# Values of a second attention layer stored head of three first and loaded straight into their blocks, with two tiles of relative products moved ahead of the keys

## The chip, the cores and the metric

The kernel runs on one core of a Trainium2 chip. It is written by hand for the five engines: TensorE (PE), VectorE (DVE), ScalarE (ACT), GpSimd (POOL) and SyncE (SP), each with its own instruction stream; they meet only at semaphores. The metric is the device time of one execution in microseconds (us). The kernel before took 413.98 us, the median of three runs (413.89, 413.98 and 415.14).

## The reference

Sixteen images of 96 x 96 pixels are cut into patches of 16 x 16, so 36 tokens an image and 576 in all, with 192 channels. Two layers follow, each an attention and a mixture of experts. The attention of the second layer is the one that is changed:

```
h = tok(x)                                            # patches @ W + b + pos_emb
h = h + L0_attn(layernorm(h))                         # 3 heads of 64
h = h + L0_ffn(layernorm(h))                          # 1 of 8 experts a token
h = h + L1_attn(layernorm(h)); h = h + L1_ffn(layernorm(h))   # 2 groups x 2 of 32 experts a token

def L1_attn(x):                                       # 12 heads of 16, S = 36
    Q, K, V = x @ Wq + bq, x @ Wk + bk, x @ Wv + bv   # split into heads
    rel = rel_emb[clip(q - k, -32, 32) + 32]
    scores = (einsum('bhqd,bhkd->bhqk', Q, K) + einsum('bhqd,qkd->bhqk', Q, rel)) / sqrt(16)
    ctx = softmax(scores) @ V
    return ctx @ Wo + bo
```

## The kernel before

Everything but the experts' weights stays in on-chip memory. The 576 tokens fill five tiles of 128 rows (NT = 5, the last one half full). The kernel is one straight program: tokens, norm(0), attention(0), norm(1), experts(0), norm(2), attention(1), norm(3), experts(1). Each engine's order is the order in which its function is written, and nothing reorders it; PE, ACT, DVE and POOL run their streams in order, and each waits at a semaphore until the partner has reached a count. SP issues nearly all transfers, in order too, so a transfer that waits holds back all that stand behind it on SP. "x16" beside a 32-bit matrix product in the trace's rows counts two records for each product of the program.

attention(1), the place of the change, goes like this before:

- PE turns normed rows x into values (five tiles, 10 products), then queries (8 products of 288 columns), then keys (8 more). DVE adds the bias to the value rows (`vrow`, L901), ACT evicts the queries into `qT` (L714).
- SP stores `vrow` to a DRAM table (L436), waits until it is there, and loads it three times into `vload` (L445), once for each 36 of 108 partitions. Heads are taken in four groups of three; partition block r of a value block may hold only head r of each group. So a masking multiplication (`mask_values`, L403) writes `vblk` from `vload` and a 0/1 pattern, once on POOL for the images 8 to 15, once on DVE for the images 0 to 7, and `value_sums` (L394) puts three indicator columns beside each group of 48, which give the softmax's sums. A group is 51 columns wide.
- The term with the relative distance is one product for each tile and half of the channels: queries of a tile times the 6 x 71 table of reversed embeddings (`emb_rev`), 426 columns. There are ten. They alternate between PSUM banks 4 and 5, so each waits for ACT's eviction two before it (L726). After each two, ACT issues the store of the tile's 128 x 852 rows to DRAM (L729, `reltab`). SP then loads them back, one transfer an image, with a row pitch one short, which turns distances into key positions (L548, `rel`). Image b needs the tile in which its last token lies: images 0 to 2 tile 0, 3 to 6 tile 1, 7 to 9 tile 2, 10 to 13 tile 3, 14 and 15 tile 4.
- The keys of the images 0 to 7 are masked into head slots by DVE from PSUM (L909, 12 instructions); those of the images 8 to 15 are evicted by ACT (L719) and masked by POOL (L670).
- The softmax loop has eight units u of two images. On PE stand, in this order: scores(u), a few products with zeros that only keep the engine busy (`keep_warm`; 12 after scores(1), 2 ahead of each turn, 1 ahead of each context), turn_probs(u-1) (L1382), context(u-2), turn_context(u-3) (L1423), and after some units an output projection. On DVE a unit is: add `rel` to the scores (L932), which waits for the loads of four images at a time (`s_rel[u // 2]`), maximum (L940), subtraction (L941), then the normalisation of unit u-2. ACT takes the exponential (L744) and evicts the turned probabilities (L750). DVE's masking of the values stands behind the subtraction of unit 0.

A row of the trace that says L1272 is any product made through the helper `mm`; the operands tell which: `wq`, `wk` for queries and keys, `emb_rev` for the relative products, `kblk,qT` for scores, `vblk,probT` for contexts, `zero_bf` for the ones that keep PE busy.

## Time and profile before

| | us |
|---|---|
| median of the runs | 413.98 |
| the profiled execution's own time | 416.9 |
| its span (first to last instruction) | 415.1 |
| PE busy in the span | 361.9 (87%) |
| DVE busy | 190.2 (46%) |
| ACT busy | 133.8 (32%) |
| POOL busy | 96.1 (23%) |

PE has work in most of the span, and the chain of work that ended last is 69% PE. The page's forty slices are 10.4 us each. PE is at 9 tenths nearly everywhere in the experts' stages and falls in four places: the start (slice 1), the steps that list the experts' jobs (7 and 8, 21 and 22), and the slice from 166 to 176 us, the 17th:

```profile
## 2 busy tenths in 40 slices
PE   4989788169999989689983499999999999999985
POOL 5300000033332025500002214323333233323300
PEclk9999999659999999969997589999999999999999
```

The second line is POOL's busy share, and the third the clock that was granted to PE, in tenths of its full 2.4 GHz; a slice with a 5 ran at 1.2 GHz. One digit is six in the slice that begins at 176 us, just behind the slice in which PE stood still. Both lie in attention(1), which runs from 149 to 206 us.

### The profile page before, as it was taken

Reading aid. Unit: us, or ns where it says so; the run is one execution under the profiler, and the core shown is the slowest. Engines: PE = TensorE matmul, PEld = TensorE weight load, DVE = VectorE, ACT = ScalarE, POOL = GpSimd, SP = SyncE. Lnnn points to the kernel's source line nnn. Section 1 sums busy time; section 2 is a strip of 40 time slices with the busy share of each in tenths; the row PEclk is TensorE's granted clock in tenths of the full one; section 3 lists DMA queues with packets and bytes.
Section 4 is the critical chain, followed back from the end, with each engine's and each line's share of the span. In section 5 each row is a group of like instructions: output and inputs, shape, how many; then the busy total and the mean of one; then the engine's idle time right before and its main releaser. Section 6 shows DMA issues by size and latency. Waiting matters only on the chain.

```text
span 415.1 us, 8953 instructions
## 1 busy us (share of the span) xinstructions
PE 361.9 (87%) x2873; PEld 237.4 (57%) x2884; DVE 190.2 (46%) x663; ACT 133.8 (32%) x301; POOL 96.1 (23%) x115
## 2 busy tenths in 40 slices
PE   4989788169999989689983499999999999999985
PEld 4866555026666665246652356666666656666664
DVE  5316366633324435177668614433343334333355
ACT  1045413014333224324432024333343334333320
POOL 5300000033332025500002214323333233323300
PEclk9999999659999999969997589999999999999999
DMA  8613985317368227881810035886697895997994
GB/s 267 185 49 86 253 240 193 114 31 188 92 153 234 65 66 162 230 219 54 224 54 17 27 84 147 223 243 178 184 247 189 221 251 158 248 265 178 240 268 117
DMA packets 64803, 68.93 MB, mean 166 GB/s; under 512 B 16269, under 2 KB 53423, under 8 KB 64652
## 3 DMA queue, kind: packets, MB, share of 16 engines
q1 hardware_dynamic: 59052, 59.11, 53.7%
q0 software_dynamic: 3312, 6.68, 5.6%
q10 hardware_dynamic: 2416, 2.85, 2.2%
q8 instruction: 13, 0.21, 0.2%
q14 instruction: 10, 0.08, 0.1%
HBM read 109.75 MB, written 10.33 MB: 289 GB/s over the span
## 4 chain that ended last, share of the span: by engine, by line
PE 69%; DVE 11%; DMA 9%; issue 3%; ACT 3%; DVEq 1%; SPq 1%; POOL 1%; ACTq 1%; POOLq 0%
PE ps L1272 58%; PE ps L1529 5%; PE ps L1509 3%; DMA w<-in_L_ffn_W 2%; DMA early<-parts 2%; DMA reltab<-early 2%; DMA parts<-yw,into 2%; PE ps L1305 1%; ACT xT L699 1%; DMA rel<-reltab 1%; PE ps L1423 1%; DVEq L365 1%; PE ps L1382 1%; DMA xg<-rows,idx 1%; POOL rel L582 1%
## 5 line engine op out<-in xcount | busy, mean ns | idle before, releaser
L1272 PE MATMUL ps<-kblk,xgT 96*64 96x384 f32 (+1 forms) x576 | 105.2, 508 | 3.3 <-DVE xgT L1156 2.0
L1272 PE MATMUL ps<-w,hid 128*64 128x192 f32 x864 | 76.8, 326 | 1.2 <-ACT hid L798 0.7
L1272 PEld LDWEIGHTS ps<-w,hid 128*64 128x64 f32 x864 | 61.8, 137 | 20.8 <-issue 12.3
L1272 PEld LDWEIGHTS ps<-kblk,xgT 96*64 96x64 f32 (+1 forms) x576 | 39.5, 141 | 46.6 <-issue 44.7
L793 ACT ACTIVATE act_rows<-ps 128x384 f32<-128x384 f32 x72 | 35.3, 490 | 73.0 <-PE ps L1272 73.0
L633 POOL DMA_INDIRECT parts<-yw,into x31 | 31.6, 1019 | 109.5 <-DVE idx L1147 106.0
L1140 DVE TENSOR_TENSOR sel<-pos,table 128x320 bf16 x80 | 36.2, 492 | 38.7 <-issue 38.6
L626 POOL DMA_INDIRECT xg<-rows,idx x38 | 38.8, 1021 | 47.5 <-DVE idx L1147 38.4
L787 ACT ACTIVATE xgT<-ps 96x256 f32<-96x256 f32 x36 | 13.7, 380 | 81.6 <-PE ps L1509 81.6
L1272 PE MATMUL ps<-zero_bf 128*128 128x512 bf16 x146 | 36.3, 384 | 1.1 <-issue 0.5
L1188 DVE CAST into<-hold 128x1 uint32<-128x1 f32 x34 | 5.2, 154 | 66.2 <-PE ps L1272 66.2
L798 ACT ACTIVATE hid<-ps 128x384 f32<-128x384 f32 x72 | 31.5, 488 | 5.8 <-PE ps L1529 5.8
L1529 PE MATMUL ps<-table,act_rows 128*128 128x128 f32 x216 | 29.8, 274 | 0.0
L1529 PEld LDWEIGHTS ps<-table,act_rows 128*128 128x128 f32 x216 | 24.6, 141 | 0.8 <-issue 0.6
L1272 PEld LDWEIGHTS ps<-zero_bf 128*128 128x128 bf16 x157 | 14.8, 100 | 16.8 <-issue 3.1
L1272 PE MATMUL ps<-info,sel 128*128 128x2 bf16 x190 | 10.2, 164 | 10.0 <-DVE sel L1140 7.5
L1272 PE MATMUL ps<-early 128*128 128x192 f32 x60 | 12.5, 379 | 5.4 <-POOL rel L582 5.4
L1272 PEld LDWEIGHTS ps<-info,sel 128*128 128x128 bf16 x190 | 10.0, 98 | 11.3 <-DVE sel L1140 7.1
L1168 DVE COPY hold<-xg 64x2 f32 x72 | 11.8, 163 | 10.3 <-DVE yw L1189 7.3
L1509 PE MATMUL ps<-table,xg 128*96 128x128 f32 x72 | 15.7, 301 | 0.4 <-DMA xg<-rows,idx 0.4
L1272 PEld LDWEIGHTS ps<-early 128*128 128x128 f32 x60 | 12.2, 228 | 5.4 <-issue 5.4
L1156 DVE COPY xgT<-table 32x64 f32 x56 | 9.1, 199 | 13.3 <-PE ps L1272 8.8
(209 smaller groups left out, 406.7 us busy)
## 6 DMA issues: line engine op xcount, KB each, us to landing
w<-in_L_ffn_W SPq DMA_DIRECT2D x60, 576.0 KB
kblk<-in_L_ffn_W SPq DMA_DIRECT2D x60, 576.0 KB
kblk<-in_L_ffn_wi SPq DMA_DIRECT2D x20, 576.0 KB
w<-in_L_ffn_wo SPq DMA_DIRECT2D x20, 576.0 KB
reltab<-early ACTq DMA_DIRECT2D x5, 426.0 KB, 5.6
parts<-rel SPq DMA_DIRECT2D x2, 960.0 KB, 6.1
early<-in_patchesT SPq DMA_DIRECT2D x6, 288.0 KB, 3.7
vload<-values SPq DMA_DIRECT2D x3, 432.0 KB
```

What stands on the lines that cost most here:

```text
L626: pool.indirect_dma_start(xg[l][s][:], None, rows_dram[l], bass.IndirectOffsetOnAxis(idx[:, s:s + 1], 0)).then_inc(s_gat[l][s], 16)
L633: pool.indirect_dma_start(part_dram[l], bass.IndirectOffsetOnAxis(into[:, s:s + 1], 0), yw[:, s, :], None, bounds_check=CHOICES[l] * NP - ...
L787: act.activation(xgT[0:CP, s], ps[0:CP, 6, 256 * s:256 * s + 256].rearrange("p (c n) -> p c n", c=CC), ACT.Identity).then_inc(s_xg[l], 1)
L793: act.activation(act_rows[:, 384 * b:384 * b + 384], ps[:, b, 0:384], ACT.Gelu if l else ACT.Relu).then_inc(s_hd[l], 1)
L798: act.activation(hid[:, 3 * b:3 * b + 3, :].rearrange("p m n -> p (m n)"), ps[:, 2 + b, 0:384], ACT.Identity).then_inc(s_ht[l], 1)
L1140: ins = dve.tensor_tensor(sel[:, s, :, UNIT * u:UNIT * u + UNIT], view(mine, [[32, NT], [0, UNIT]]), view(slots, [[0, NT], [1, UNIT]]), AL ...
L1156: ins = dve.tensor_copy(xgT[CP:128, s, 1, UNIT * u:UNIT * u + UNIT], view(table[CP:128, bass.ds(e + (WHERE["ident"][0] + CP), 1)], [[0, UN ...
L1168: ins = dve.tensor_copy(hold[mine, s, :], xg[l][s][mine, bass.ds(e * 2 + D, 2)])
L1188: dve.tensor_copy(into[:, s:s + 1], hold[:, s, 1:2])
L1272: return pe.matmul(o, a, b, start=start, stop=stop, skip_group_check=True)
L1509: ins = pe.transpose(ps[0:CP, 6, o:o + 128], xg[l][s][:, CP * c:CP * c + CP], ident)
L1529: ins = pe.transpose(ps[:, 2 + b, 128 * m:128 * m + 128], act_rows[:, 384 * b + 128 * m:384 * b + 128 * m + 128], ident)
```

## The change

Value rows. DVE now writes `vrow` with the channels permuted: head r of the three in a group comes first, so the columns 64 r to 64 r + 63 hold head r of all four groups. The DRAM table then has 64 adjacent columns for each r, and SP loads only these into partition block r of `vblk`, 256 bytes a token and 144 KB a transfer, where it was 768 bytes and 432 KB. `vload` and both masking multiplications are gone.

Value blocks. A block is now 256 columns wide: three times 64 for the heads, 64 for the sums. POOL fills all of `vblk` with zeros and writes the indicator columns once, while layer 0 is under way, behind the last context product of attention(0) and ahead of layer 0's expert weights. SP waits for that (`value_blocks_blank`) before its loads.

Context products. A group's operand is read from the block as four runs of 16 columns, 64 columns apart, so 64 columns where it was 51 adjacent ones; the result lies 64 columns apart in PSUM, and the DVE views follow.

Relative products. Tiles 0 and 1 (four products) move ahead of the key projections on PE, and their evictions and stores ahead of the two key evictions on ACT. Tiles 2 to 4 stay behind the keys.

```diff
+VB = D + 64
-        vload = sb("vload", [TR, NI, D])
-        vblk = sb("vblk", [TR, NI * (D + 12)])
+        vblk = sb("vblk", [TR, NI * VB])
-        def mask_values(eng, half, done):
...
 # SP, values(l)
                 sp.wait_ge(s_vst[l], 16)
+                if l:
+                    sp.wait_ge(s_vv[1], 1)
...
-                        by_image = bass.AP(value_dram[1], 0, [[D, L], [L * D, NI], [1, D]])
-                        sp.dma_start(vload[r * L:(r + 1) * L], by_image).then_inc(s_vld[1], 16)
+                        by_place = bass.AP(value_dram[1], n * r, [[D, L], [L * D, NI], [1, n]])
+                        sp.dma_start(view(vblk[r * L:(r + 1) * L, 0:1], [[VB, NI], [1, n]], n * r), by_place).then_inc(s_vld[1], 16)
 # POOL, ahead of weights(0)
             pool.wait_ge(s_table, 16)
+            pool.wait_ge(s_cp[0], U[0])
+            pool.memset(vblk[:], 0.0).then_inc(s_pad, 1)
+            pool.wait_ge(s_pad, 18)
+            pool.tensor_copy(view(vblk[:, 0:1], [[VB, NI], [16, 4], [1, 3]], D),
+                             view(cst("triple", TR), [[0, NI], [0, 4], [1, 3]])).then_inc(s_vv[1], 1)
...
-            mask_values(pool, 1, s_vp)
 # ACT: the key evictions move behind tiles 0 and 1
-                    for co in range(CC):
-                        act.wait_ge(s_kp, 4 + 3 + co)
...
                     for t in range(NT):
+                        if t == 2:
+                            for co in range(CC):
+                                act.wait_ge(s_kp, 4 + 3 + co)
...
 # DVE
-                        dve.tensor_tensor(vrow[:, t, :], ps[:, 4 + t % 2, 0:D], bv[:], ALU.add).then_inc(s_vtr, 1)
+                        by_group = [[48, 4], [16, 3], [1, 16]]
+                        dve.tensor_tensor(view(vrow[:, t, 0:1], [[16, 4], [64, 3], [1, 16]]), view(ps[:, 4 + t % 2, 0:1], by_group),
+                                          view(bv[:, 0:1], by_group), ALU.add).then_inc(s_vtr, 1)
...
-                    if u == 0 and l:
-                        mask_values(dve, 0, s_vv)
 # PE
+                def relative(t):
+                    for c in range(CC):
+                        r = CC * t + c
+                        if r >= 2:
+                            pe.wait_ge(s_rs, r - 1)
+                        mm(ps[:, 4 + c, 0:6 * W_REL], qT[:, c, t * 128:(t + 1) * 128],
+                           emb_rev[:].rearrange("p h w -> p (h w)")).then_inc(s_rp, 1)
...
+                if l:
+                    pe.wait_ge(s_q[1], 3)
+                    pe.wait_ge(s_pad, 5)
+                    pe.wait_ge(s_vtr, NT + NT)
+                    relative(0)
+                    relative(1)
...
-                    pe.wait_ge(s_q[l], 4)
...
+                    pe.wait_ge(s_q[1], 4)
+                    for t in range(2, NT):
+                        relative(t)
...
                             if l:
-                                ins = mm(ps[64 * i:64 * i + 64, 4 + u % 2, wide * g:wide * (g + 1)], p, vblk[:, at + wide * g:at + wide * (g + 1)])
+                                at = VB * (2 * u + i) + 16 * g
+                                ins = mm(ps[64 * i:64 * i + 64, 4 + u % 2, 64 * g:64 * g + 64], p, view(vblk[:, 0:1], [[64, 4], [1, 16]], at))
```

PE's instructions in attention(1), from the query projections to the first context, as they stand in the program before (`emb_rev` are the relative products, `zero_bf` the products that keep PE busy, `table,prob` turns the probabilities):

```order
L1272 MATMUL ps<-xT,wq 96x288 x8
L1272 MATMUL ps<-xT,wk 96x288 x8
L1272 MATMUL ps<-emb_rev,qT 128x426 x10
L1272 MATMUL ps<-kblk,qT 36x216 x8
L1272 MATMUL ps<-zero_bf 128x512 x14
L1382 MATMUL ps<-table,prob 108x128 x4
L1272 MATMUL ps<-kblk,qT 36x216 x4
L1272 MATMUL ps<-zero_bf 128x512 x2
L1382 MATMUL ps<-table,prob 108x128 x4
L1272 MATMUL ps<-zero_bf 128x512
L1272 MATMUL ps<-vblk,probT 64x51 x8
```

and after the change:

```order
L1262 MATMUL ps<-xT,wq 96x288 x8
L1262 MATMUL ps<-emb_rev,qT 128x426 x4
L1262 MATMUL ps<-xT,wk 96x288 x8
L1262 MATMUL ps<-emb_rev,qT 128x426 x6
L1262 MATMUL ps<-kblk,qT 36x216 x8
L1262 MATMUL ps<-zero_bf 128x512 x14
L1380 MATMUL ps<-table,prob 108x128 x4
L1262 MATMUL ps<-kblk,qT 36x216 x4
L1262 MATMUL ps<-zero_bf 128x512 x2
L1380 MATMUL ps<-table,prob 108x128 x4
L1262 MATMUL ps<-zero_bf 128x512
L1262 MATMUL ps<-vblk,probT 64x64 x8
```

Four of the ten relative products stand ahead of the keys, and a context product is 64 columns wide; everything else is as it was, in number and order.

ACT's instructions at the same place before, from the evictions of the queries on (`early` is the on-chip buffer of the relative rows, `reltab` their table in DRAM, `hid` the buffer for the keys of the images 8 to 15):

```order
L714 ACTIVATE qT<-ps,bq 96x288 [waits queries_in_psum] x3
L719 ACTIVATE hid<-ps,bk 96x288 [waits keys_in_psum] x2
L726 ACTIVATE early<-ps 128x426 [waits rel_in_psum] x2
L729 DMA reltab<-early 128x852 [waits rel_rows_ready]
L726 ACTIVATE early<-ps 128x426 [waits rel_in_psum] x2
L729 DMA reltab<-early 128x852 [waits rel_rows_ready]
L726 ACTIVATE early<-ps 128x426 [waits rel_in_psum] x2
L729 DMA reltab<-early 128x852 [waits rel_rows_ready]
```

and after the change:

```order
L704 ACTIVATE qT<-ps,bq 96x288 [waits queries_in_psum] x3
L716 ACTIVATE early<-ps 128x426 [waits rel_in_psum] x2
L719 DMA reltab<-early 128x852 [waits rel_rows_ready]
L716 ACTIVATE early<-ps 128x426 [waits rel_in_psum] x2
L719 DMA reltab<-early 128x852 [waits rel_rows_ready]
L711 ACTIVATE hid<-ps,bk 96x288 [waits keys_in_psum] x2
L716 ACTIVATE early<-ps 128x426 [waits rel_in_psum] x2
L719 DMA reltab<-early 128x852 [waits rel_rows_ready]
```

Two tiles of evictions with their stores have passed the two key evictions.

## Rows read from the trace of the kernel before

**Rows 1.** Waits, 155 to 206 us: who for whom, us in total, times, longest.
```profile
DVE score L932 <- DMA rel<-reltab: 11.2, 1, 11.2
```
**Rows 2.** Timeline, 152 to 178 us: start, us, engine, line, op, out<-in, [idle before <-releaser].
```profile
152.52 4.04 PE L1272 MATMUL ps<-xT,wq 96*96 96x288 f32 x16
155.63 0.50 ACT L714 ACTIVATE qT<-ps,bq 96x288 f32<-96x288 f32 x1 [0.47 <-PE ps L1272]
156.19 1.35 SPq L445 DMA_DIRECT2D vload<-values  x3
...
156.40 4.04 PE L1272 MATMUL ps<-xT,wk 96*96 96x288 f32 x16
160.28 8.10 PE L1272 MATMUL ps<-emb_rev,qT 96*128 96x426 f32 x20
...
161.20 0.53 ACT L726 ACTIVATE early<-ps 128x426 f32<-128x426 f32 x1 [0.22 <-PE ps L1272]
161.91 0.53 ACT L726 ACTIVATE early<-ps 128x426 f32<-128x426 f32 x1 [0.19 <-PE ps L1272]
162.47 0.35 ACTq L729 DMA_DIRECT2D reltab<-early  x1
...
168.31 1.66 PE L1272 MATMUL ps<-kblk,qT 96*36 96x216 f32 x16
...
170.13 2.97 PE L1272 MATMUL ps<-zero_bf 128*128 128x512 bf16 x13 [0.16 <-issue]
174.69 0.61 DVE L932 TENSOR_TENSOR score<-ps,rel 128x432 f32<-128x432 f32 x1 [11.20 <-DMA rel<-reltab]
176.62 1.75 DVE L403 TENSOR_TENSOR vblk<-vload,table 108x1536 f32<-108x1536 f32 x1
...
177.23 0.67 PE L1382 MATMUL ps<-table,prob 128*108 128x128 f32 x4 [4.14 <-ACT prob L744]
```
**Rows 3.** Chain that ended last, same place: start us, us, what.
```profile
170.83 3.77 DMA rel<-reltab
```
**Rows 4.** Windows: stretch, length, busy PE PEld DVE ACT POOL, PEclk, DMA share, GB/s.
```profile
178.00:184.00 6.00, 5.64 (x37) 2.77 (x37) 4.37 (x9) 2.10 (x4) 0.00 (x0) 0.50 0.79 190
```
**Rows 5.** Timeline, 185 to 190 us: one unit of the softmax loop.
```profile
185.12 0.60 PE L1382 MATMUL ps<-table,prob 128*108 128x128 f32 x4
...
186.83 0.93 PE L1272 MATMUL ps<-kblk,qT 96*36 96x216 f32 x8
...
187.80 0.61 DVE L932 TENSOR_TENSOR score<-ps,rel 128x432 f32<-128x432 f32 x1 [0.58 <-PE ps L1272]
...
188.88 0.68 PE L1272 MATMUL ps<-vblk,probT 108*64 108x51 f32 x16
...
189.48 0.42 PE L1423 MATMUL ps<-table,ctxr 128*96 128x128 f32 x2
...
189.83 0.93 PE L1272 MATMUL ps<-kblk,qT 96*36 96x216 f32 x8
```
**Rows 6.** Timeline, 45 to 48 us: a context of layer 0, 195 columns.
```profile
45.65 1.54 PE L1272 MATMUL ps<-vblk,probT 108*64 108x195 f32 x16 [1.52 <-DVE ctxr L959]
```
**Rows 7.** Tile reltab: transfers from issue to landing.
```profile
DMA to landing us min/median/max: 4.3/5.6/6.9
```
**Rows 8.** Windows: the value loads of layer 0, then those of layer 1.
```profile
32.00:35.00 3.00, 3.00 (x14) 1.96 (x12) 1.93 (x5) 1.55 (x4) 0.00 (x0) 1.00 0.77 142
158.00:163.00 5.00, 5.00 (x19) 2.68 (x17) 5.00 (x12) 2.18 (x5) 2.91 (x5) 1.00 0.84 171
```
**Rows 9.** Groups of POOL by form, 0 to 60 us.
```profile
L582 POOL MEMSET rel<- 128x3456 f32 x1 | 3.0, 2987 | 0.1
```
**Rows 10.** DVE's keys of layer 1 by form: duration ns min/median/max, first and last start.
```profile
L909 DVE TENSOR_SCALAR kblk<-ps,bk,table x12: 565/566/573, 157.6 to 162.9; 96x288 f32<-96x288 f32 x12
```
**Rows 11.** Windows at the start of experts(1).
```profile
238.00:242.00 4.00, 3.86 (x12) 1.65 (x14) 1.10 (x7) 0.49 (x1) 0.94 (x1) 0.50 0.19 56
242.00:243.00 1.00, 1.00 (x6) 0.27 (x2) 0.00 (x0) 0.00 (x0) 0.00 (x0) 0.71 0.00 0
```

More of the change, by code:

```diff
@@ L240, in vit_tower @@
         njobs = sb("njobs", [1, 1], I32)
-        combT = vload[0:32].rearrange("p i n -> p (i n)")[:, 0:NP]
+        combT = vblk[0:32, 0:NP]
         b1all = sb("b1all", [128, 32, MC])
@@ L299, in vit_tower @@
         s_decay = sem("decay_loaded")
-        s_q, s_kv, s_ka, s_vp, s_vv, s_sp, s_sr, s_sh, s_ex, s_ptp, s_pt, s_cp, s_cn = [
+        s_q, s_kv, s_ka, s_vv, s_sp, s_sr, s_sh, s_ex, s_ptp, s_pt, s_cp, s_cn = [
             [sem(f"{n}{l}") for l in range(2)] for n in (
                 "queries_ready", "keys_by_vector", "keys_by_scalar",
-                "values_masked_pool", "values_masked", "scores_in_psum", "scores_read", "scores_shifted",
+                "value_blocks_blank", "scores_in_psum", "scores_read", "scores_shifted",
                 "exp_ready", "probsT_in_psum", "probsT_ready", "context_in_psum",
@@ L383, in load_part, with value_sums @@
             eng.dma_start(parts[LAST:, k, 0:NT - 1], part_dram[l][at + NT * LAST:at + TOK].rearrange("(p t) n -> p t n", t=NT - 1)).then_inc(s_parts[k], 16)
-        def value_block(l, b):
-            groups = 4 if l else 1
-            return b * (D + 3 * groups), groups, D // groups
-        def value_sums(eng, l, half):
-            at, groups, n = value_block(l, half * NI // 2)
-            wide = n + 3
-            return eng.tensor_copy(view(vblk[:, 0:1], [[groups * wide, NI // 2], [wide, groups], [1, 3]], at + n),
-                                   view(cst("triple", TR), [[0, NI // 2], [0, groups], [1, 3]]))
-        def mask_values(eng, half, done):
-            value_sums(eng, 1, half)
-            eng.wait_ge(s_vld[1], 16 * 3)
-            at, groups, n = value_block(1, half * NI // 2)
-            wide = n + 3
-            eng.tensor_tensor(view(vblk[:, 0:1], [[groups * wide, NI // 2], [wide, groups], [1, n]], at),
-                              view(vload[:], [[D, NI // 2], [n, groups], [1, n]], half * NI // 2 * D),
-                              view(cst("vhead1", TR), [[0, NI // 2], [n, groups], [1, n]]), ALU.mult).then_inc(done[1], 1)
+        def value_sums(eng, half):
+            return eng.tensor_copy(view(vblk[:, 0:1], [[D + 3, NI // 2], [1, 3]], half * NI // 2 * (D + 3) + D),
+                                   view(cst("triple", TR), [[0, NI // 2], [1, 3]]))
         block = ctx.enter_context(nc.Block())
@@ L716, in attention @@
                 if l:
-                    for co in range(CC):
-                        act.wait_ge(s_kp, 4 + 3 + co)
-                        act.activation(keys_half[:, co], ps[0:CP, KEY_BANK[2 * co + 1], 0:HALF], ACT.Identity,
-                                       bias=bk[:, co:co + 1]).then_inc(s_ka[1], 1)
                     for t in range(NT):
+                        if t == 2:
+                            for co in range(CC):
+                                act.wait_ge(s_kp, 4 + 3 + co)
+                                act.activation(keys_half[:, co], ps[0:CP, KEY_BANK[2 * co + 1], 0:HALF], ACT.Identity,
+                                               bias=bk[:, co:co + 1]).then_inc(s_ka[1], 1)
                         for c in range(CC):
@@ L911, in attention @@
                 if l == 0:
-                    value_sums(dve, 0, 0)
-                    value_sums(dve, 0, 1).then_inc(s_vv[0], 1)
+                    value_sums(dve, 0)
+                    value_sums(dve, 1).then_inc(s_vv[0], 1)
                     dve.wait_ge(s_decay, 32)
@@ L1337, in attention @@
                 if l:
-                    pe.wait_ge(s_q[l], 4)
-                    pe.wait_ge(s_pad, 5)
-                    pe.wait_ge(s_vtr, NT * l + NT)
-                    for r in range(CC * NT):
-                        t, c = r // CC, r % CC
-                        if r >= 2:
-                            pe.wait_ge(s_rs, r - 1)
-                        mm(ps[:, 4 + r % 2, 0:6 * W_REL], qT[:, c, t * 128:(t + 1) * 128],
-                           emb_rev[:].rearrange("p h w -> p (h w)")).then_inc(s_rp, 1)
+                    pe.wait_ge(s_q[1], 4)
+                    for t in range(2, NT):
+                        relative(t)
                 def scores(u):
@@ L1389, in context @@
                         pe.wait_ge(s_vv[l], 1)
-                        if l == 0:
-                            pe.wait_ge(s_vld[0], 16 * 3)
-                    if u == nu // 2 and l:
-                        pe.wait_ge(s_vp[1], 1)
+                        pe.wait_ge(s_vld[l], 16 * 3)
                     if l and u >= 2:
```

9 lines of the change are left out of this document (5 added, 4 removed).

## The prediction

> **What bounds the kernel now.** I read first the page's slices of PE: outside the experts' stages it stands still in few places, and one of them, from 166 to 176 us, lies in attention(1), just where the change works. Then the waits of that stretch: the longest on anything that leads back to PE is DVE's first addition of the relative term, 11.2 us for the loads of `rel` [rows 1]. The timeline gives the order of events [rows 2]. PE does queries (152.52), keys (156.40), ten relative products (160.28 to 168.3), the scores of units 0 and 1 (168.31) and 14 zero products (170.13, 2.97 us, so to 173.10). Then it stands still until 177.23, 4.13 us, because the first probabilities are not there. The chain says why: the first store of relative rows is issued at 162.47 [rows 2], the stores take up to 6.9 us to land [rows 7], SP's loads begin at 169.35, the load of image 3, issued at 170.83, takes 3.77 us [rows 3], and DVE starts at 174.69 [rows 2]. So a DMA round trip sets the end here, not PE's work.
>
> After this gap PE is not at its pace either. Its clock is 0.50 from 178 to 184 us, the lower level of 1.2 GHz [rows 4], after the 4 us in which it had nothing to do, and DVE spends 1.75 us on the value mask between units 0 and 1 [rows 2]. Later the loop has a steady unit of 3.00 us (186.83 to 189.83), and PE's instructions follow one another in it [rows 5].
>
> **The change part by part.** The profiled execution took 416.9 us with a span of 415.1; the median of the runs is 413.98, 2.9 lower. I take the difference off the median, as it lies in one stage of 57 us.
>
> *Relative products of tiles 0 and 1 ahead of the keys.* PE's work between 156.4 and 168.3 keeps its number of instructions, so its end stays at about 168.3. What moves is the store. Products 0 and 1 need three query evictions; the third ends at 156.13 [rows 2], before PE ends the queries. From the first relative product to the first store is 162.47 - 160.28 = 2.19 us; from 156.4 that gives 158.6, and the second store comes about 1.6 us later (ten products in 8.10 us are 1.62 a tile), 160.2. Both are 3.9 us earlier. A store lands in 4.3 to 6.9 us, median 5.6 [rows 7]: store 1 by 164.5 to 167.1, median 165.8. The load of image 3 then takes 3.8 us [rows 3]: `rel` for units 0 and 1 is there between 168.3 and 170.9. Scores(0) are half of the 1.66 us from 168.31, so ready by 169.2. DVE starts unit 0 between 169.2 and 170.9 instead of 174.69. From there to the first turn it is 177.23 - 174.69 = 2.54 us, so the probabilities are ready at 171.7 to 173.4. But PE has the 14 zero products in its stream until 173.10 first. So the turn starts at 173.1: the gap of 4.13 us goes, and nothing more, because the zero products now end last. Term 1: -4.1 us.
>
> The keys come 3.2 us later (two tiles of 1.62 us ahead of them). DVE's keys ended at 163.5 [rows 2] and end at 166.7, still before 168.3. ACT's key evictions move later by about as much, and POOL's masking of the keys with them, to some 171; scores(4) need it at about 179. Both are covered, by the last six relative products and by the first four units.
>
> *No stall, no low clock, no mask.* From the turn at 177.23 to scores(4) at 186.83 are 9.60 us before. The same instructions at the pace of the later units: a turn 0.60, a unit without its context turn (3.00 less 189.83 - 189.48 = 0.35) 2.65, a whole unit 3.00 [rows 5], together 6.25. Term 2: -3.35 us. It takes the clock to stay at 2.4 GHz, which it did in all of this stage as long as PE had work, and unit 1 on DVE to follow unit 0 at once, which it can, since the 1.75 us of masking are gone. Unit 2 needs the loads up to image 7, which stand behind store 2. That store is issued at about 165.8 as before (the six products behind the keys end where the ten ended). With 4.3 to 5.6 us it lands at 170.1 to 171.4, and the load of image 7 by 173.9 to 175.2. DVE wants it at 173.7 + 1.0 = 174.7. So there is little slack; at the upper end, 6.9 us, it is 1.8 us late.
>
> *Wider contexts.* 64 columns instead of 51, eight units, all on PE's stream. Bounds: nothing, if the weight loads between these short products already set their pace; or the rate of the query projections, 4.04 us for 8 x 288 columns, 1.75 ns a column: 8 x 13 x 1.75 = 0.18 us a unit, 1.5 us in all. Between them lie the nearest rows, which have the same form of 8 products on two halves of the array: 195 columns 1.54 us [rows 6], 51 columns 0.68 us [rows 5], so 0.86 / 144 = 6.0 ns a column, 0.08 us a unit. Term 3: +0.6 us.
>
> *Value loads and stores.* 0.44 MB instead of 1.33 MB. Layer 0 loads blocks of the same size in 256-byte pieces: three microseconds at 142 GB/s hold all of it, while the 768-byte pieces of layer 1 moved at 171 GB/s in a stretch that they shared with other transfers [rows 8]. So the new loads, issued at 156.2 [rows 2], are in by about 160.3 and no longer take bandwidth from the stores of relative rows. I count nothing for it beyond term 1; it is a reason to trust the middle of the landing times. The contexts wait for these loads only at 175. SP's new wait is for something done at about 51 us; behind it are queued the loads and all of `rel`, and it costs nothing.
>
> *POOL's fill of `vblk`.* 4096 columns at 2987 / 3456 ns each [rows 9] are 3.5 us, after the last context of layer 0 at 47.2 [rows 6]; POOL's slices on the page read 0 from 21 to 83 us. At worst, if it held up DVE's group sums for all its time, +3.5 us; but DVE's twelve key instructions, half of which ran beside POOL's masking of keys, all took 565 to 573 ns [rows 10]. Nothing. DVE's permuted bias addition: the same 192 columns, nothing; at twice its time PE's value projections would end some 1 us later.
>
> Sum: -4.1 - 3.35 + 0.6 = -6.9 us. On the profiled execution 416.9 - 6.9 = 410.0; on the median **407.1 us**.
>
> *The clock in experts(1).* Before it stood at 0.50 from 238 to 242 us and rose in the next microsecond [rows 11], some 4.7 us after the experts' first product. All of this moves up by 7 us. If the rise comes 2.5 us earlier or later with respect to the work, that is up to 1.3 us either way, for half speed. No term, but part of the range.
>
> **The rivals.**
> A, late loads: the table's stores and loads stay near the slow end (6.9 us). Then unit 0 starts at 170.9 and unit 2 waits 1.8 us, so 408.9. For it: one store took 6.9 us [rows 7], and the DMA engines now have stores, value loads and loads of `rel` in one stretch. Against it: 0.9 MB less to move. The Trainium skill (DMA: Bandwidth & Descriptors, Specifications) says that pieces below 512 bytes don't reach the line rate; the trace shows 142 GB/s for them beside 171 [rows 8], which agrees in direction. By that rule alone, at half rate, the value load would end 2.6 us later than I say, still near the first store's start.
>
> B, strided operand: the context product now reads runs of 16 columns 256 bytes apart. If PE reads them at half rate, a unit has 128 columns' worth: 8 x 77 x 6.0 ns = 3.7 us instead of 0.6, 410.2. For it: no product of the trace reads its moving operand so. Against: a run is 64 bytes long. The Trainium skill (Advanced Engine Details and Errata, Memory Cachelines) says that SBUF is read at full rate as long as accesses fall in the same 16-byte line; by that a run of 16 four-byte values costs nothing and the sum stays, while its sentence that any broken pattern slows matmuls is on PSUM, where these results are still adjacent in 64s. No run here shows it yet.
>
> C, slower: the same place, but each column group costs so much that the context becomes the longest piece of a unit. It must eat terms 1 and 2, 7.5 us over eight units, 0.93 us each, so a context of 1.6 us, which is the 1.54 us of 195 columns [rows 6]. That is the point from which the change loses. At 2 us a context, 1.32 us more a unit and 10.6 in all, it is 417.1.
>
> D, nothing: the early stores land no earlier, since the value loads ahead of them hold the engines, or the loads for unit 2 do; the gap merely moves from unit 0 to unit 2, and the low clock with it. 413 to 414.
>
> **How the numbers follow.** The forecast, 0.65: 405.2 to 409.3 with term 3 at its bounds and the clock's 1.3 us. A 0.14, B 0.09, C 0.04, D 0.04, and 0.04 for a gain beyond 8.5 us, by a clock that does not fall in the listing of the jobs. The range, 404.9 to 410.4, leaves out C, D, part of B and most of the last, 0.17 in all. A measurement tells a change from none at about 0.3%, 1.2 us. Faster 0.92, same 0.04, slower 0.04.
>
> **What would show it.** Step 1: the first `reltab` store at 158.6, DVE's first score before 171, no idle time of PE ahead of the first turn, and that turn at 173.1, right behind the zero products. Step 2: PEclk 1.00 from 173 to 200 us, and scores(4) within 6.3 to 6.5 us of the first turn. Step 3: a context of 0.7 to 0.8 us and a unit of 3.05 to 3.1. Attention's last product ends near 199.4 instead of 206.3. It would be wrong if PE stands still ahead of unit 2 (A, D) or if a context takes over 1 us (B, C).

## The result, and the profile after the change

| | before | after |
|---|---|---|
| median of four runs each, measured together | 414.56 | 409.80 |
| lowest to highest | 413.89 to 415.31 | 408.33 to 412.03 |
| the profiled execution's own time | 416.9 | 410.7 |
| its span | 415.1 | 408.9 |

The ratio is 0.9856, with a 95% interval of 0.9819 to 0.9894, and 0.9836 (0.9801 to 0.9872) when both kernels were measured once more. The forecast, 407.1 of 413.98, is a ratio of 0.9834. By these ratios the change makes the kernel 6 to 7 us faster. The two medians of the table, of four runs each, are 4.8 us apart (0.9885, inside the first interval).

The page of the changed kernel, its forty slices of 10.2 us each (PE's busy tenths, POOL's, and the clock granted to PE), and its row for the stores of relative rows:

```profile
## 2 busy tenths in 40 slices
PE   4989789159999989999874499999999999999994
POOL 5300300030432020700002313332333223322300
PEclk9999999557999999999995599999999999999999
...
reltab<-early ACTq DMA_DIRECT2D x5, 426.0 KB, 3.6
```

The six that stood in PE's line where the first turn is waited for is a nine, and the six in the clock's line of that place is gone too. The last row names each store's size and its median time to landing: 3.6 us, where it was 5.6 [rows 7]; the smallest and the largest of the five are

```profile
DMA to landing us min/median/max: 3.3/3.6/4.4
```

The timeline of the changed kernel's attention(1), with the columns of [rows 2]:

```profile
158.27 3.19 PE L1262 MATMUL ps<-emb_rev,qT 96*128 96x426 f32 x8
159.21 1.35 SPq L431 DMA_DIRECT2D vblk<-values  x3
...
160.45 0.35 ACTq L719 DMA_DIRECT2D reltab<-early  x1
...
164.89 11.04 SPq L534 DMA_DIRECT2D rel<-reltab  x16
...
169.94 1.66 PE L1262 MATMUL ps<-kblk,qT 96*36 96x216 f32 x16
...
170.91 0.61 DVE L924 TENSOR_TENSOR score<-ps,rel 128x432 f32<-128x432 f32 x1 [2.53 <-PE ps L1262]
...
171.53 3.20 PE L1262 MATMUL ps<-zero_bf 128*128 128x512 bf16 x14
...
173.01 0.56 ACT L734 ACTIVATE prob<-score 128x432 f32<-128x432 f32 x1 [0.53 <-DVE score L933]
...
174.56 0.60 PE L1380 MATMUL ps<-table,prob 128*108 128x128 f32 x4
...
180.65 0.93 PE L1262 MATMUL ps<-kblk,qT 96*36 96x216 f32 x8
...
182.70 0.69 PE L1262 MATMUL ps<-vblk,probT 108*64 108x64 f32 x16
...
183.31 0.42 PE L1419 MATMUL ps<-table,ctxr 128*96 128x128 f32 x2
...
183.67 0.93 PE L1262 MATMUL ps<-kblk,qT 96*36 96x216 f32 x8
```

Three things are to be seen. DVE's first addition now waits for PE's scores and no longer for the loads, so the round trip through DRAM is off the path. The first turn (L1380, 174.56) carries no bracket: it stands right behind the zero products. And the next unit takes 3.02 us (180.65 to 183.67). The clock behind the turn, in the columns of [rows 4]:

```profile
178.00:184.00 6.00, 6.00 (x70) 3.56 (x66) 5.07 (x12) 2.71 (x6) 0.00 (x0) 1.00 1.05 331
```

1.00 where it was 0.50: PE works at 2.4 GHz and does 70 records instead of 37 in these 6 us.

Both profiles stage by stage. "wv1" is the start of attention(1)'s value projections; the first turn and scores(4) are counted from there.

| us | before | after | difference |
|---|---|---|---|
| start of the span to experts(0)'s first product | 88.33 | 88.02 | -0.3 |
| from there to wv1 | 60.63 | 62.81 | +2.2 |
| wv1 to the first turn | 28.27 | 23.73 | -4.5 |
| first turn to scores(4) | 9.60 | 6.09 | -3.5 |
| scores(4) to the end of the last output product | 19.45 | 19.50 | 0.0 |
| from there to experts(1)'s first product | 31.87 | 31.83 | 0.0 |
| experts(1) to the end of the span | 176.96 | 176.92 | 0.0 |

So attention(1) takes 49.3 us instead of 57.3, 8.0 less, and 2.2 of it seem to be lost ahead of it, in experts(0). These windows are the changed kernel's, at the start of experts(0) (length, busy time of the five engines, clock, DMA share, GB/s):

```profile
92.00:94.00 2.00, 2.00 (x9) 0.81 (x6) 0.00 (x0) 0.49 (x1) 0.00 (x0) 0.50 0.00 0
94.00:96.00 2.00, 2.00 (x13) 1.54 (x14) 0.22 (x1) 1.36 (x3) 0.00 (x0) 0.50 0.36 58
96.00:98.00 2.00, 2.00 (x12) 0.89 (x10) 0.99 (x2) 0.27 (x1) 0.94 (x1) 0.73 0.78 249
```

The kernel before had a clock of 0.90 from 92 to 94 us and 1.00 from there on. The experiments show that a late rise does not need the change: the second one below has the layer 0 of the kernel before, word for word, and rises late too:

```profile
92.00:94.00 2.00, 2.00 (x8) 0.71 (x6) 0.09 (x1) 0.49 (x1) 0.00 (x0) 0.50 0.20 53
94.00:96.00 2.00, 2.00 (x10) 1.16 (x7) 0.00 (x0) 0.87 (x2) 0.00 (x0) 0.50 0.00 0
96.00:98.00 2.00, 2.00 (x19) 1.26 (x19) 0.40 (x2) 0.87 (x2) 0.34 (x1) 0.97 0.61 147
```

Counted from experts(0)'s first product (88.02 us in the changed kernel, 89.52 in this one), the clock rises in the tenth microsecond there and in the seventh here, and the stretch to wv1 takes 62.8 and 61.7 us. So this run shows 1.1 of the 2.2 us to be independent of the change. One with the changed layer 0 (the last tile with its exponential first) has 1.00 from 92 us on, and reaches wv1 0.8 us before the kernel before does. Over twelve profiles the stretch takes 60.4 to 62.8 us.

### The profile page after: what moved, and what is told of

Same layout as the page of the kernel before. It is cut to its first block, busy times and chain, and to the rows that moved or that the text cites. A ratio compares the mean times of both kernels' runs of the same rounds, so it can differ in the third digit from the quotient of the medians.

```text
span 408.9 us, 8964 instructions
## 1 busy us (share of the span) xinstructions
PE 362.3 (89%) x2884; PEld 236.8 (58%) x2884; DVE 188.6 (46%) x661; ACT 134.0 (33%) x301; POOL 96.3 (24%) x115
## 4 chain that ended last, share of the span: by engine, by line
PE 74%; DVE 10%; DMA 6%; issue 2%; ACT 2%; SPq 2%; DVEq 1%; ACTq 1%; POOL 1%; POOLq 0%
PE ps L1262 62%; PE ps L1525 6%; PE ps L1505 3%; DMA early<-parts 2%; DMA parts<-yw,into 2%; DMA ctxr<-in_L_tok_b 2%; PE ps L1295 1%; PE ps L1419 1%; PE ps L1380 1%; ACT xT L689 1%; DVEq L365 1%; DMA xg<-rows,idx 1%; SPq L397 1%; SPq L396 1%; ACTq L683 1%
## 5 line engine op out<-in xcount | busy, mean ns | idle before, releaser
L1262 PE MATMUL ps<-kblk,xgT 96*64 96x384 f32 (+1 forms) x576 | 106.9, 515 | 2.5 <-DVE xgT L1146 2.0
L1262 PEld LDWEIGHTS ps<-w,hid 128*64 128x64 f32 x864 | 61.8, 137 | 20.3 <-issue 11.8
L612 POOL DMA_INDIRECT xg<-rows,idx x38 | 38.8, 1021 | 49.3 <-DVE idx L1137 40.2
L1262 PE MATMUL ps<-zero_bf 128*128 128x512 bf16 x157 | 39.3, 387 | 0.0
L1262 PE MATMUL ps<-early 128*128 128x192 f32 x60 | 11.4, 357 | 5.4 <-POOL rel L568 5.4
L1137 DVE TENSOR_SCALAR idx<-ps 128x1 uint32<-128x1 f32 x38 | 8.5, 224 | 12.6 <-PE ps L1262 11.6
L1262 PEld LDWEIGHTS ps<-early 128*128 128x128 f32 x60 | 11.2, 213 | 5.4 <-issue 5.4
```

Of the source, the lines that this page charges most:

```text
L612: pool.indirect_dma_start(xg[l][s][:], None, rows_dram[l], bass.IndirectOffsetOnAxis(idx[:, s:s + 1], 0)).then_inc(s_gat[l][s], 16)
L1137: dve.tensor_scalar(idx[:, s:s + 1], ps[:, 7, 8 * s:8 * s + 1], ps[:, 7, 8 * s + 1:8 * s + 2], None, ALU.add).then_inc(s_idx[l], 1)
L1262: return pe.matmul(o, a, b, start=start, stop=stop, skip_group_check=True)
```

## The experiments

Every run is read at the same places. The table has all of them; the medians are of six runs (of four for after, of twelve for "order only" and "extra bytes ahead", of one for "before again"). They come from several measurements, in which the median of the kernel before was 414.56 to 416.64, so rows are to be compared by their ratios.

| kernel | first turn after wv1 | end of attention after wv1 | store to landing, min/median/max | median | ratio to before |
|---|---|---|---|---|---|
| before | 28.27 | 57.31 | 4.3/5.6/6.9 | | |
| before again | 29.00 | 57.72 | 5.0/6.0/7.1 | 416.79 | |
| after | 23.73 | 49.32 | 3.3/3.6/4.4 | 409.80 | 0.9856 (0.9819 to 0.9894) |
| after again | 23.73 | 49.31 | 3.4/3.7/4.6 | 409.31 | 0.9836 (0.9801 to 0.9872) |
| values only | 25.10 | 50.72 | 2.7/3.6/4.3 | 411.43 | 0.9881 (0.9848 to 0.9913) |
| order only | 29.13 | 56.87 | 5.8/6.4/7.8 | 415.45 | 0.9986 (0.9960 to 1.0011) |
| extra bytes ahead | 28.69 | 55.83 | 5.7/6.5/7.5 | 416.81 | 1.0018 (0.9991 to 1.0046) |
| extra bytes behind | 23.75 | 49.33 | 3.3/3.5/4.4 | 409.24 | 0.9850 (0.9820 to 0.9880) |
| eight zero products | 22.87 | 48.45 | 3.0/3.7/4.3 | 408.20 | 0.9818 (0.9787 to 0.9850) |
| last tile behind | 22.49 | 48.12 | 3.0/3.4/4.4 | 407.18 | 0.9776 (0.9746 to 0.9807) |
| exponential first | 21.56 | 47.23 | 3.1/3.6/4.7 | 406.55 | 0.9795 (0.9758 to 0.9832) |
| POOL held back | 21.25 | 47.15 | 3.1/3.5/4.4 | 406.33 | 0.9777 (0.9753 to 0.9801) |

**Values only.** The changed kernel with all ten relative products behind the keys, on PE and ACT as before:

```diff
# ACT
                     for t in range(NT):
-                        if t == 2:
+                        if t == 0:
# PE
-                    pe.wait_ge(s_q[1], 3)
                     pe.wait_ge(s_pad, 5)
                     pe.wait_ge(s_vtr, NT + NT)
-                    relative(0)
-                    relative(1)
...
-                    for t in range(2, NT):
+                    for t in range(NT):
```

> The change without its second half: all ten relative products stay behind the keys. Times are counted from PE's first value projection of layer 1 (148.96 us before, 150.83 after); the first turn stands at +28.3 before and +23.7 after, scores(4) at +37.9 and +29.8. Theory 1 (the value load's 0.9 MB held up the stores of relative rows): the stores leave at +13.5 as before, but land in about 3.6 to 4.4 us as after instead of 5.6 to 6.9; the rel loads begin at about +17.9 instead of +20.4, DVE starts unit 0 at about +22.8 and the first turn stands at about +25.4. No mask, so from there to scores(4) 6.1 us if the clock stays at 1.00. Scores(4) at +31.5, total 6.2 us below before, ratio 0.985. Rival (bandwidth has no part in it, only the order on PE and ACT): landing times as before, the first turn at +28, only the mask and a little of the clock saved, 1.5 to 2 us below before, ratio 0.996.

Measured: 0.9881. Attention(1) is 6.6 us shorter than before, though the stores are issued as late as there. What answers in its chain of waits to [rows 3] (start, us, what) is

```profile
164.72 2.88 DMA reltab<-early
167.62 4.46 DMA rel<-reltab
```

7.36 us from the store of tile 1 to the end of the loads. The last piece of the value loads ends 11.2 us after wv1 here, before the first store is issued at 13.5; in the kernel before it ended at 18.1. The values by themselves carry five sixths of the gain in the stage.

**Order only.** The kernel before with `relative(0)`, `relative(1)` ahead of the keys and ACT's key evictions behind them, as in the diff of the change; value table, masks and `vload` stay as before.

> The kernel before with only the relative products of tiles 0 and 1 ahead of the keys; loads of 768 bytes and both masks stay. Theory 1: the first store leaves at +9.6 but shares the engines with 1.33 MB of value loads, lands in 5 to 7 us, the rel loads begin at +15.5 to +16.5, unit 0 starts by +21 to +22, so the first turn at +24 to +24.5; the mask between units 0 and 1 costs 1.8 us more ahead of the second turn. Scores(4) at +32 to +32.5, total some 5.5 us below before, ratio 0.987. Rival (the mask or the slow landing keeps most of the stall): unit 0 starts after +24, a gap of over 2 us stays on PE, the clock falls to 0.50 and the total is less than 3 us below before. If each half alone gives over 5 us and both together 8 us in this stage, the halves are worth less together than apart, because both pull at one gap.

Measured: 0.9986, no gain that can be told from none. The store goes out 9.63 us after wv1, as in the changed kernel (9.62), and not 13.51 as before. But the first turn comes at 29.13 instead of 28.27 (29.00 when the kernel before was profiled again). Its chain:

```profile
162.44 7.75 DMA reltab<-early
170.19 0.02 issue
170.21 7.50 DMA rel<-reltab
...
180.34 1.10 PE ps L1390 x4
```

15.27 us for what took 7.36 in the experiment before. And its timeline has the issue of the bulk load that stands in the way:

```profile
160.11 1.35 SPq L445 DMA_DIRECT2D vload<-values  x3
```

The 1.33 MB of values, issued at 160.11, move until 171.96 us, where the last of their 768-byte pieces ends. So the store of tile 1 (162.44 to 170.19) shared the DMA engines with them from its start to its end, and the loads of `rel` behind it for their first 1.8 us. The clock is 0.50 from 178 to 184 us, as in [rows 4]. The theory that the order carries term 1 falls here, and the rival holds. The halves give -6.6 and -0.4 in attention(1), together -8.0: the order is worth 1.4 us once the bytes are gone, and next to nothing with them.

One thing moves with the order that the edit does not name: SP issues its value loads 8.4 to 9.0 us after wv1 in the nine profiles with two tiles ahead of the keys, and 7.1 to 7.5 in the three without, because the store of the value rows, issued at 4.15 in all of them, lands later. Here it is 8.90, against 7.23 in the kernel before, so the bulk load ends later too, and part of what the order loses with the old bytes may come from that. No run shows why that store lands later.

**Eight zero products.** After the change the first turn waits for nothing but PE's own stream. Does filler set it?

```diff
                     if u == 1:
-                        keep_warm(3, WARM_SOFTMAX)
+                        keep_warm(3, 8 if l else WARM_SOFTMAX)
```

> The changed kernel with 8 instead of 12 zero products after scores(1), in layer 1 only. Theory (after the change the zero products end last ahead of the first turn): the exponential of unit 0 ended at 173.57, the turn started at 174.56; four products of 0.21 us less bring the turn 0.85 us forward, and the whole stage with it, ratio to the changed kernel 0.998. Rival (something else, the scores or the exponential, ends last): the turn stays where it is, PE is idle for 0.85 us, same time.

Measured: the turn 0.86 us earlier, the end of attention 0.87, the ratio 0.9818. As expected: the zero products were the limit. They aren't any longer, since PE's first weight load of the turn now waits 0.26 us for the exponential. The ratio alone could not be told from that of the changed kernel.

**Last tile behind.** Real work in place of filler: tile 4's relative products stand behind scores(1), where the twelve zero products were, and the load of ACT's exponential table stands ahead of their evictions.

```diff
-                    for t in range(2, NT):
+                    for t in range(2, NT - 1):
                         relative(t)
...
-                    if u == 1:
+                    if u == 1 and l:
+                        relative(NT - 1)
+                    elif u == 1:
                         keep_warm(3, WARM_SOFTMAX)
```

> The changed kernel with the relative products of tile 4 behind scores(1), in place of the 12 zero products of layer 1; ScalarE loads its table for exponentials ahead of tile 4's evictions. Theory (PE's own stream bounds this stage after the change): scores(0) come 1.6 us earlier, at about the end of DVE's keys, the first turn stands behind real work at about +21.3 instead of +23.7, and the stage is 2.4 us shorter than after the change, ratio to before 0.980. The last load of relative rows comes 1.7 us later, needed only by unit 6. Rival (the loads of images 0 to 3 end last once PE is out of the way): unit 0 starts no earlier than about +19.5 and the gain is under 1 us.

Measured: 0.9776, attention(1) 1.2 us shorter than after the change, but the turn at 22.49, more than a microsecond behind what was expected. The timeline says why:

```profile
169.13 1.03 DVE L936 TENSOR_TENSOR score<-score,top 128x432 f32<-128x432 f32 x1
...
171.15 0.56 ACT L737 ACTIVATE prob<-score 128x432 f32<-128x432 f32 x1 [0.42 <-ACT early L718]
...
171.76 0.65 PE L1383 MATMUL ps<-table,prob 128*108 128x128 f32 x4 [1.17 <-ACT prob L737]
```

The exponential waits for the eviction that now stands ahead of it on ACT, and DVE's subtraction takes 1.03 us, where it was 0.78 in the changed kernel and 0.61 before.

**Extra bytes ahead.** The changed kernel with two more loads, each of 0.44 MB in pieces of 768 bytes as `vload` had, between its value loads. They go into memory that holds nothing then; nobody reads them. SP waits for them ahead of the weights of experts(1).

```diff
+                        if r < 2:
+                            by_image = bass.AP(value_dram[1], 0, [[D, L], [L * D, NI], [1, D]])
+                            sp.dma_start(extra[r * L:(r + 1) * L], by_image).then_inc(s_extra, 16)
```

> The changed kernel with two more loads of 0.44 MB each in pieces of 768 bytes, queued among its value loads on SP, into memory that nobody reads before it is loaded anew: the bytes of before without the masks. Theory (bytes ahead of the relative rows set the stall; e2 had both changes of order and the old bytes and stalled as before): the stores of relative rows land in 5 to 7 us instead of 3.6, DVE starts unit 0 at about +26 after the first value projection instead of +20, the first turn stands at about +28 instead of +23.7, and the stage ends near +54 instead of +49.3; ratio to before 0.993 to 0.997. Rival (the masks were the cause, or SP's order): no more than 1 us longer than the changed kernel, stage +49.5 to +50.5.

Measured: 1.0018, all of the gain in time is gone. The stores need 6.5 us, as in "order only" (6.4), and the chain is

```profile
159.61 6.48 DMA reltab<-early
...
170.44 5.60 DMA rel<-reltab
...
178.67 1.10 PE ps L1386 x4
```

In attention(1) 1.5 us of the 8.0 are left, and the stage ends at 55.83 where 54 was expected. The interval of the ratio has room for 0.4 us of these 1.5; where the rest went is open. This kernel has PE's wait of 4.8 us and a clock of 0.72 from 178 to 184, but no mask.

**After and before again**, beside it, so that the three share their measurement.

> The changed kernel once more, for its time and for the clock in experts(0), where nothing was changed. Theory (the 2.2 us that its first trace lost from the first expert product of layer 0 to layer 1's first value projection, 62.8 us against 60.6, are scatter of the moment at which PE's clock rises again): attention(1) takes 49.3 us from the first value projection to the last output product to within 0.1, while that other stretch may be anything from 60.5 to 62.9; time 407 to 410. Rival (the filling of the value blocks or the moved code costs it): 62.8 again.

> The kernel before once more, for the same stretch of experts(0). Theory (scatter): anything from 60.5 to 62.9 us, and attention(1) 57.3 us to within 0.3. Rival (only kernels with the change lose there): 60.6 again.

Measured: the stage repeats to 0.01 us in the changed kernel (23.73, 49.31), and to 0.7 and 0.4 us in the one before, a little more than expected. From experts(0)'s first product to wv1 the changed kernel takes 61.81 us and the one before 60.70.

Over the twelve profiles the clock rises in that stretch in the fourth or fifth microsecond behind the first product (60.4 to 60.7 us), in the seventh (61.5 to 61.8) or, in the first profile of the changed kernel alone, in the tenth (62.8). Early are both profiles of before and three of the nine with the changed layer 0. Late are "order only", which has the layer 0 of before (61.7), and the other six. So a late rise does not need the changed layer 0, and the changed layer 0 does not always bring it. Whether it is more frequent with it stays open.

The 8.0 us of the stage alone would be a ratio of 0.981. The three kernels with this stage have 0.9856, 0.9836 and 0.9850. The late rise, up to 2.4 us, can account for the difference, but no run isolates it.

**Exponential first.** On top of "last tile behind": the exponential of unit 0 stands between the two evictions of tile 4, and that tile's store behind the exponential of unit 1.

```diff
-                        for c in range(CC):
+                        for c in range(1 if t == NT - 1 else CC):
+                            relative_row(t, c)
...
# behind the exponential of unit u
+                    if l and u == 0:
+                        relative_row(NT - 1, 1)
+                    if l and u == 1:
+                        relative_store(NT - 1)
```

> e4 with ScalarE's order changed: the exponential of unit 0 now goes between the two evictions of tile 4, and that tile's store behind the exponential of unit 1. In e4 the exponential was ready to start at 170.16 and started at 171.15. Theory (ScalarE's order ended last there): the first turn at +21.6 instead of +22.5, stage +47.3 instead of +48.1, ratio to before 0.976. Rival (DVE's subtraction, or PE, ends last): less than 0.3 us.

Measured: the turn at 21.56, as expected, and attention(1) 0.9 us shorter. Now the loads appear again, one unit later:

```profile
168.06 1.04 DVE L947 TENSOR_TENSOR score<-score,top 128x432 f32<-128x432 f32 x1
...
171.62 0.61 DVE L938 TENSOR_TENSOR score<-ps,rel 128x432 f32<-128x432 f32 x1 [0.73 <-DMA rel<-reltab]
```

The ratio, 0.9795, can't be told from that of the kernel without it, 0.9776.

**POOL held back.** On top of that, to test the reading of the 1.04 us: POOL's second six masking multiplications of keys wait for DVE's subtraction of unit 0.

```diff
                 pool.wait_ge(s_ka[1], co + 1)
+                if co:
+                    pool.wait_ge(s_sh[1], 1)
```

> e8, and GpSimd waits with its second six key masks until DVE has done the subtraction of unit 0. In e8 and e4 that subtraction took 1.03 us while GpSimd was masking, in the later units 0.61. Theory (the two engines hold each other up on operations that read and write only on-chip memory): the subtraction of unit 0 takes 0.61 us, the first turn comes 0.4 us earlier than in e8 (+21.15 instead of +21.56) unless PE's own stream then ends last, stage +46.9 to +47.2; scores(4) still find their keys. Rival (the long subtraction has another cause): it stays above 0.9 us, the turn at +21.56.

Measured: the subtraction takes 0.61 us, the turn comes at 21.25 instead of 21.56, and unit 2 waits 0.17 us longer for its loads:

```profile
169.22 0.61 DVE L949 TENSOR_TENSOR score<-score,top 128x432 f32<-128x432 f32 x1
...
169.97 4.15 POOL L663 TENSOR_TENSOR kblk<-hid,table 96x288 f32<-96x288 f32 x6 [2.68 <-DVE score L949]
...
172.62 0.61 DVE L940 TENSOR_TENSOR score<-ps,rel 128x432 f32<-128x432 f32 x1 [0.90 <-DMA rel<-reltab]
```

The stage gains 0.1 us. Its ratio is 0.9777 (0.9753 to 0.9801); the three with the last tile behind can't be told apart in time.

**Extra bytes behind.** The same two extra loads, but issued behind the sixteen loads of `rel`. It tells whether the bytes cost by their number or by their place.

```diff
                              sheared).then_inc(s_rel[b // 4], 16)
+            for r in range(2):
+                by_image = bass.AP(value_dram[1], 0, [[D, L], [L * D, NI], [1, D]])
+                sp.dma_start(extra[r * L:(r + 1) * L], by_image).then_inc(s_extra, 16)
```

> e5 with its two extra loads behind the sixteen loads of relative rows instead of ahead of them: the same bytes, later in SP's queue. Theory (only bytes that move ahead of the first stores and loads of relative rows cost anything): the first turn at +23.7 and the stage at +49.3 to +49.5, as in the changed kernel. Rival (a larger total of bytes in the stage costs it wherever it stands): the stage stays above +52.

Measured: 0.9850, 23.75, 49.33, landings 3.3/3.5/4.4: like the changed kernel. Only bytes ahead of the relative rows cost.

## Why the prediction was right, and where it was not

**The mechanism** held but for the cause of term 1. The store went out 9.62 us after wv1 (9.6 by the prediction), PE's wait ahead of the first turn is gone, the turn stands behind the zero products, and the clock stays at 1.00. DVE starts its first score 20.1 us after wv1, just ahead of the bracket of 20.2 to 21.9. Three signs lie a little outside what was named, all on the fast side: scores(4) follow the turn by 6.09 us (6.3 to 6.5), a context takes 0.69 us (0.7 to 0.8) and a unit 3.02 (3.05 to 3.1). The time lies in the range, 2.7 us above the forecast by its median and 0.9 by its ratio (408.0 of 413.98), but what it took for the sum was partly wrong.

**Term 1, -4.1 us, was -4.5; its cause was given wrongly.** The prediction derives it from the order: stores 3.9 us earlier, landing in the 5.6 us of [rows 7], then 3.8 us for the load of image 3 as in [rows 3]. Both durations were carried over from the row of before as if they belonged to the transfers. They belong to what else is queued. With the order alone they became 7.75 and 7.50 us, and ate the whole head start of 3.9 us; with the values alone 2.88 and 4.46. The failed step is the sentence "I count nothing for it beyond term 1": with the old 1.33 MB on the engines the order gains nothing, so the 0.9 MB less are the larger part of term 1. That the term's size came out nearly right is luck: the zero products end last either way, so that a landing 2 us sooner was not needed. Rival D names the right mechanism, value loads that hold the engines, and gave it 0.04; it is true of the order alone, which is not the change. What the rows offered: in [rows 8] the value loads and the table's stores stand in the same stretch, at a DMA share of 0.84. The new value loads themselves were put at 7.2 to 11.3 us after wv1 (156.2 to 160.3) and moved from 8.4 to 13.5, which cost nothing that shows.

The rest of the difference, 4.54 instead of 4.13, lies ahead of the turn: PE's zero products end 23.9 us after wv1 (174.73) instead of 24.1 (173.10), and the turn's record overlaps them by 0.17.

**Term 2, -3.35 us, was -3.5, and nearly all of it is the clock.** From the first turn to scores(4), in the columns of [rows 4], for before, before again, "order only", "extra bytes ahead" and after:

```profile
177.23:186.83 9.60, 9.08 (x68) 4.81 (x69) 7.15 (x13) 2.20 (x5) 0.00 (x0) 0.64 0.88 229
178.14:187.42 9.28, 9.12 (x68) 5.03 (x69) 7.14 (x13) 2.21 (x5) 0.00 (x0) 0.64 0.96 260
180.34:188.64 8.30, 8.14 (x68) 4.49 (x69) 7.14 (x13) 2.21 (x5) 0.00 (x0) 0.73 0.94 258
178.67:186.31 7.64, 7.48 (x67) 4.30 (x68) 5.49 (x11) 2.21 (x5) 0.00 (x0) 0.78 0.94 243
174.56:180.65 6.09, 6.09 (x70) 3.68 (x68) 4.51 (x10) 2.22 (x5) 0.00 (x0) 1.00 0.86 212
```

A mean clock of 0.64 over 9.60 us means 6.9 us at 1.2 GHz; in the next three rows it is 6.7, 4.5 and 3.4. Work at half the clock loses half of that time: 3.5, 3.3, 2.2 and 1.7 us. Longer than the last row they are by 3.5, 3.2, 2.2 and 1.55. So the clock accounts for the difference both in the three kernels with the value mask and in the fourth, which has none. On PE the mask shows at the second turn of the kernel before alone, with 0.35 us:

```profile
180.81 1.10 PE L1382 MATMUL ps<-table,prob 128*108 128x128 f32 x4 [0.35 <-ACT prob L744]
```

DVE's 1.75 us ran beside a PE at half its clock. What they would cost beside a PE at full clock no run shows, as every kernel with the mask has the stall. The prediction named clock and mask together and did not split the term.

**Term 3, +0.6 us, was about +0.1.** The context's row is 0.69 us and 0.61 to the next instruction, where it was 0.68 and 0.60 [rows 5]. That is 0.01 a unit; the whole stretch behind scores(4) is 0.05 us longer. The interpolation between 51 and 195 columns, 6.0 ns a column, assumed that the cost rises evenly. It doesn't here: thirteen more columns, a quarter, cost nothing that shows, and the weight loads of these sixteen records, 0.55 us in both traces, are the likely pace, though no run here measured them by themselves. The lower bound, which the prediction gave with this very reason, was the one to take.

**Two trailing steps** were priced at nothing and cost nothing: POOL's fill takes 3.52 us at 46.87 (3.5 by the prediction), and the stretch from experts(1)'s first product on takes 176.92 us instead of 176.96; its clock is 0.50 at first in both traces.

**The rivals.** A (late loads, 408.9) forecast a wait of unit 2. It was absent, since the stores land in at most 4.4 us. It comes up only in the kernels whose turn is 2 us earlier still, with 0.7 and 0.9 us. Rival A cites the Trainium skill (DMA: Bandwidth & Descriptors, Specifications): pieces below 512 bytes stay under the line rate. No run shows harm from that here: the value loads in 256-byte pieces hold nobody up, and the stores beside them land faster. B and C (a context operand in strided runs at half rate or worse) are refuted by the 0.69 us. Against B the prediction set the Trainium skill (Advanced Engine Details and Errata, Memory Cachelines), that accesses within one 16-byte line of SBUF run at full rate. The row agrees: runs of 16 four-byte values cost PE nothing.

**The sum.** The stage gave 8.0 us where 6.9 were forecast: 0.4 by term 1, 0.15 by term 2, 0.55 by term 3. The time shows 6 to 7 us of them. The scatter of experts(0) ahead of the stage is large enough for the rest, but that it is the cause is not shown. The prediction counted such scatter, 1.3 us, for experts(1) and not for experts(0).

## What to carry to other kernels

The duration of a transfer in a trace can be that of its neighbours too, as the 2.88 and 7.75 us of one store show: before an order is changed to start a latency-bound round trip sooner, look at what bulk load is queued at that moment, and first make that smaller or put it behind. Here an earlier issue into a full queue gained nothing, and the round trip into an emptier one was worth most of the gain. When a wait has gone, look at what stands next in the stream: here it was filler, worth another 0.9 us of the stage by deleting a third of it, and 1.2 by putting real work there. And where two things share a stretch, as the low clock and the mask did, their durations do not add up to what removing them gains.

## What the runs showed of the hardware

A DVE instruction whose two inputs lie in on-chip memory outside PSUM (the subtraction, `score<-score,top`) takes 0.61 us alone and 1.03 to 1.04 us in the two kernels in which it falls wholly beside POOL's masking of keys; with POOL held back, it is 0.61 again, and the two subtractions behind it, which then overlap POOL's work in part, take 0.71 and 0.69. In the changed kernel it begins while POOL's last masking is under way and takes 0.78. POOL pays as well. Its twelve maskings in "last tile behind" (duration in ns min/median/max, first and last start) are

```profile
L661 POOL TENSOR_TENSOR kblk<-hid,table x12: 658/662/1027, 163.4 to 170.7; 96x288 f32<-96x288 f32 x12
```

Eleven of the twelve take about 0.66 us. The slowest, 1.03, starts at 169.66, while the long subtraction (169.13 to 170.16) runs. The additions on DVE that read one input from PSUM (`score<-ps,rel`) stay at 0.59 to 0.61 us beside the same POOL work. The Trainium skill (SBUF — State Buffer, Who interferes with whom) says that a DVE instruction with two SBUF inputs contends with a GpSimd instruction that reads SBUF. The 0.61 and 1.03 us agree with it.

The granted clock of PE rose, in experts(0) and for the same code, at different times from one execution to the next: in the window from 92 to 94 us it was 0.50, 0.84, 0.90 and 1.00 in different profiles, and counted from the first product it rose in the fourth to tenth microsecond. PE had been busy in that window in each of them. The stretch from the first product to attention(1) took 60.4 to 62.8 us with it. Together with the first product itself, which came between 87.6 and 89.6 us, this put the start of attention(1) between 148.2 and 151.5 us. A difference of 2 us between single profiles of this kernel is therefore to be read by stages, each from its own start.
